# A recommendation tower in fp32: one more product reads its factor from PSUM, and the split and helper work is shared out anew

### What is the reference?

```python
e = jnp.stack([tbl_f[ids[:, f]] for f in range(32)], axis=1)      # (1024, 32, 64)
def _cin_layer(h, x0, W, b):
    z = jnp.einsum('bhd,bmd->bhmd', h, x0).reshape(bsz, H * M, d)
    return relu(jnp.einsum('bcd,oc->bod', z, W) + b[None, :, None])
out0 = _cin_layer(e, e, W0, b0)                                   # 128 maps
direct1 = _cin_layer(out0[:, :64], e, W1, b1)                     # 128 maps
z = jnp.sum(jnp.concatenate([out0[:, 64:], direct1], axis=1), axis=-1)
h = jnp.maximum(jnp.concatenate([z, dense_ctx], axis=1) @ W_top1 + b_top1, 0.0)
h = jnp.maximum(h @ W_top2 + b_top2, 0.0)
y = h @ W_top3
```

### What was edited?

Unit (1,3) takes its factor from PSUM in the middle steps: ScalarE copies it into the layer-1 accumulator of the block before, once pool1 has read that. pool1 is moved to the units (1,0) and (1,1), pool0 to (1,2) and (1,3). GpSimd takes far columns of (1,2) too, and reads its gather indices without a copy. Split banks go from 23 to 26 of 40 in a step. TensorE runs the split passes of (1,3) ahead of the whole banks of (0,0).

```diff
+COPY_LATE_AT = FULL_STEP.index((1, 3)) - 1
-SPLIT_COLS = {(0, 0): 4 * BANK, (1, 0): 5 * BANK, (1, 1): 9 * BANK // 2, (1, 2): 9 * BANK // 2, (1, 3): 5 * BANK}
-FAR_COLS = {(1, 0): 3 * BANK, (1, 3): 7 * BANK // 2}
+SPLIT_COLS = {(0, 0): 4 * BANK, (1, 0): 5 * BANK, (1, 1): 6 * BANK, (1, 2): 11 * BANK // 2, (1, 3): 11 * BANK // 2}
+FAR_COLS = {(1, 0): 7 * BANK // 2, (1, 2): 7 * BANK // 2, (1, 3): 7 * BANK // 2}
+NEAR, LATE = (1, 1), (1, 3)
...
+        late = [out1[1 - b][:, :].rearrange("p (t n) -> p t n", t=1) for b in range(2)]
... GpSimd: gather reads rows[:, 4 * k + s] in place of idx_now, pick() is gone
-                    gather(c + 4, j, 0, 1)
+                    gather(c + 4, j, 0, 2)
                 if is_far(c, (1, 0)):
                     far_low(at(c, j), *slots(c, 1), (1, 0))
                 if c + 4 < NB:
-                    gather(c + 4, j, 1, 4)
+                    gather(c + 4, j, 2, 4)
+                if is_far(c, (1, 2)):
+                    far_low(at(c, j), *slots(c, 3), (1, 2))
... VectorE, step
+                    elif x == LATE and 0 < c < NB - 1:
+                        dve.wait_ge(late_ready, k)
+                        product(sslot, late[b], rot[c % ROTS])
... TensorE, step
+                    if before and x[0] == 0:
+                        split_before()
                     if x[0] == 0 and c + 1 < DIRECT:
                         pairs(c + 1, acc, start=True)
                     elif x[0] == 0:
                         turn_pairs(k + 1)
...
                     whole_part(x, index, slot, sslot, acc)
-                    if before:
-                        kb, far = ...
-                        split_part(before[0], index - 1, before[2], before[3], before[1], ...)
+                    if before and x[0] == 1:
+                        split_before()
... ScalarE
+            def copy_late(k, b, nth):
+                h = LATE[1]
+                act.wait_ge(hid_loaded[b][h], nth * HID_DMAS[h] * 16)
+                act.wait_ge(sums1_ready, k)
+                nc.scalar.copy(late[b][:, 0, :], hid[b][:, h, :]).then_inc(late_ready, 1)
-            POOL1_AT = {1: (0, 7), 3: (7, 10), 4: (10, BS)}
+            POOL1_AT = {1: (0, 8), 2: (8, BS)}
-            POOL0_AT = {2: (0, 5), 3: (5, 11), 4: (11, BS)}
+            POOL0_AT = {3: (0, 8), 4: (8, BS)}
                     high_part(unit_index(k, pos), slot, sslot, x, is_far(c, x))
...
+                    if pos == COPY_LATE_AT and 0 < c < NB - 1:
+                        copy_late(k, b, nth_of(c, j, 2))
```

More of the change, by code:

```diff
@@ L50 @@
 COPY_HID_AT = L0_POS
+COPY_LATE_AT = FULL_STEP.index((1, 3)) - 1
 SPLIT_FROM = 1
 NS = NT - SPLIT_FROM
-SPLIT_COLS = {(0, 0): 4 * BANK, (1, 0): 5 * BANK, (1, 1): 9 * BANK // 2, (1, 2): 9 * BANK // 2, (1, 3): 5 * BANK}
-FAR_COLS = {(1, 0): 3 * BANK, (1, 3): 7 * BANK // 2}
-NEAR = (1, 1)
+SPLIT_COLS = {(0, 0): 4 * BANK, (1, 0): 5 * BANK, (1, 1): 6 * BANK, (1, 2): 11 * BANK // 2, (1, 3): 11 * BANK // 2}
+FAR_COLS = {(1, 0): 7 * BANK // 2, (1, 2): 7 * BANK // 2, (1, 3): 7 * BANK // 2}
+NEAR, LATE = (1, 1), (1, 3)
 def split_tiles(layer):
@@ L84, in is_far @@
 def is_far(c, x):
-    return x in FAR_COLS and c + (x == (1, NHT - 1)) < NB - 1
+    return x in FAR_COLS and (c > 0 or x != (1, 2)) and c + (x == (1, 3)) < NB - 1
+FARS = [(c, x) for c in range(NB) for x in FULL_STEP if is_far(c, x)]
 def fars(k, x):
-    return 2 * k + (1 if x == (1, 0) else 2)
+    return FARS.index((k, x)) + 1
 def slots(c, pos):
@@ L125, in build_tower @@
         rows = sb("rows", [P, NB * 4], i32)
-        idx_now = [sb(f"idx_now{g}", [P, 4], i32) for g in range(2)]
         gathered = [sb(f"gathered{g}", [P, 4 * D]) for g in range(2)]
@@ L194, in build_tower @@
         rows_ready = sem("rows_ready")
-        idx_ready = sem("idx_ready")
         gather_done = [sem(f"gather_done{g}") for g in range(2)]
@@ L210, in build_tower @@
         near_ready = sem("near_ready")
+        late_ready = sem("late_ready")
         first_loaded = sem("first_loaded")
@@ L411, in _ @@
                                     ALU.add).then_inc(rows_ready, 1)
-            def pick(k, g):
-                nc.gpsimd.tensor_copy(idx_now[g][:, :], rows[:, bass.ds(k * 4, 4)]).then_inc(idx_ready, 1)
             def gather(c, j, first=0, last=4):
@@ L421, in gather @@
                     wait(pool, store_done[g], (nth - 1) * 32)
[L422 to L425, removed]
                 for s in range(first, last):
@@ L428, in gather @@
                         out=gathered[g][:, s * D:(s + 1) * D], out_offset=None, in_=table,
-                        in_offset=bass.IndirectOffsetOnAxis(ap=idx_now[g][:, s:s + 1], axis=0),
+                        in_offset=bass.IndirectOffsetOnAxis(ap=rows[:, 4 * k + s:4 * k + s + 1], axis=0),
                     ).then_inc(gather_done[g], 16)
@@ L439, in _ @@
             pool.wait_ge(rows_ready, 1)
-            pick(0, 0)
             gather(0, None)
@@ L727, in step, with split_before @@
                     acc = out1[b] if x[0] == 1 else layer0_acc(c)
+                    def split_before():
+                        kb, far = (k - 1, is_far(c - 1, before[0])) if pos == 0 else (k, is_far(c, before[0]))
+                        split_part(before[0], index - 1, before[2], before[3], before[1],
+                                   fars(kb, before[0]) if far else None)
+                    if before and x[0] == 0:
+                        split_before()
                     if x[0] == 0 and c + 1 < DIRECT:
@@ L736, in step @@
                     whole_part(x, index, slot, sslot, acc)
-                    if before:
-                        kb, far = (k - 1, is_far(c - 1, before[0])) if pos == 0 else (k, is_far(c, before[0]))
-                        split_part(before[0], index - 1, before[2], before[3], before[1],
-                                   fars(kb, before[0]) if far else None)
+                    if before and x[0] == 1:
+                        split_before()
                     before = x, acc, slot, sslot
@@ L858, in step @@
                         pool1(k - 1, nb, *POOL1_AT[pos], unit_index(k, 0))
-                if order is LAST_STEP:
-                    pool1(k - 1, nb, *POOL1_AT[US - 1], unit_index(k, 0))
             steps(act, step)
```

### What did one profiled run look like?

The page is one execution under the profiler, slowest core; times in us unless marked ns, Lnnn a source line. Parts: engine busy times, 40 slices in busy tenths (PEclk is TensorE's granted clock), DMA queues, the critical chain, the costliest instruction groups (busy, mean ns, idle before and its releaser), DMA issues.

```text
span 2093.4 us, 23482 instructions
## 1 busy us (share of the span) xinstructions
PE 2055.0 (98%) x7116; PEld 1311.5 (63%) x7116; DVE 2027.9 (97%) x784; ACT 1590.7 (76%) x4938; POOL 1329.1 (63%) x450
## 2 busy tenths in 40 slices
PE   3999999999999999999999999999999999999999
PEld 1666666666666666666666666666666666666664
DVE  4999999999999999999999999999999999999992
ACT  2778778778778778778778778778778778778774
POOL 4667667667667667667667667667667667666210
PEclk9999999999999999999999999999999999999999
DMA  6787677777677677677777677777776677677640
GB/s 192 181 198 163 173 188 161 173 188 161 172 190 160 172 188 161 173 189 161 173 188 160 173 189 159 174 190 156 175 190 157 174 191 156 174 191 157 165 89 1
DMA packets 163520, 351.98 MB, mean 168 GB/s; under 512 B 24609, under 2 KB 84769, under 8 KB 163266
## 3 DMA queue, kind: packets, MB, share of 16 engines
q1 hardware_dynamic: 155202, 342.09, 68.1%
q0 software_dynamic: 8192, 8.40, 1.6%
HBM read 187.34 MB, written 12.59 MB: 96 GB/s over the span
## 4 chain that ended last, share of the span: by engine, by line
PE 92%; DVE 3%; issue 2%; DMA 1%; ACT 1%; POOL 1%; SPq 0%; DVEq 0%; POOLq 0%; ACTq 0%
PE out L594 89%; DVE prods L491 2%; PE out L667 1%; DVE low L518 1%; DMA gathered<-table,idx_now 1%; PE out L714 1%; POOL gathered L427 1%; DMA hid<-act 0%; ACT out L801 0%; PE out L703 0%; PE out L717 0%; PE out L696 0%; PE spare L703 0%; PE spare L696 0%; ACT prod_hi L763 0%
## 5 line engine op out<-in xcount | busy, mean ns | idle before, releaser
L594 PE MATMUL out<-prods,w_sb 128*128 128x512 f32 (+1 forms) x2304 | 998.9, 574 | 33.3 <-DVE prods L499 21.2
L436 POOL TENSOR_TENSOR low<-prods,prod_hi 128x1536 fp32r<-128x1536 f32 x125 | 474.3, 3794 | 605.6 <-ACT prod_hi L763 605.6
L491 DVE TENSOR_TENSOR prods<-rot,hid 128x4096 f32<-128x4096 f32 x193 | 851.2, 4410 | 5.2 <-DMA hid<-act 5.2
L427 POOL DMA_INDIRECT gathered<-table,idx_now x256 | 785.7, 3069 | 60.0 <-issue 53.0
L594 PEld LDWEIGHTS out<-prods,w_sb 128*128 128x128 f32 x2304 | 433.2, 190 | 433.0 <-issue 361.3
L518 DVE TENSOR_TENSOR low<-prods,prod_hi 128x2304 fp32r<-128x2304 f32 (+3 forms) x320 | 630.8, 1972 | 2.1 <-ACT prod_hi L765 2.0
L765 ACT CAST prod_hi<-prods 128x2304 fp32r<-128x2304 f32 (+3 forms) x320 | 515.9, 1612 | 139.3 <-PE out L594 103.9
L594 PE MATMUL out<-prod_hi,w_hi 128*128 128x512 f32 (+1 forms) x1536 | 616.7, 469 | 3.0 <-DVE low L518 2.8
L491 DVE TENSOR_TENSOR prods<-rot,spare 128x4096 f32<-128x4096 f32 x126 | 555.2, 4406 | 5.4 <-ACT spare L777 5.4
L594 PE MATMUL out<-low,w_hi 128*128 128x512 f32 (+1 forms) x1536 | 489.3, 386 | 0.0
L763 ACT CAST prod_hi<-prods 128x1536 fp32r<-128x1536 f32 x125 | 197.2, 1578 | 302.9 <-PE out L594 300.2
(11 more groups left out here) (54 smaller groups left out, 513.6 us busy)
## 6 DMA issues: line engine op xcount, KB each, us to landing
rot<-xs SPq DMA_DIRECT2D x256, 512.0 KB, 7.3
hid<-act SPq DMA_DIRECT2D x128, 512.0 KB, 7.8
hid<-act SPq DMA_DIRECT2D x256, 256.0 KB, 7.7
base<-xs SPq DMA_DIRECT2D x64, 512.0 KB, 6.3
xs<-gathered SPq DMA_DIRECT2D x64, 128.0 KB, 7.0
stack<-turn_hi SPq DMA_DIRECT2D x124, 64.0 KB
stack<-turn_lo SPq DMA_DIRECT2D x124, 64.0 KB
gathered<-table,idx_now POOLq DMA_INDIRECT x256, 7.5
```

Of the source, the lines that this page charges most:

```text
L427: nc.gpsimd.indirect_dma_start(out=gathered[g][:, s * D:(s + 1) * D], out_offset=None, in_=table, in_offset=bass.IndirectOffsetOnAxis(ap=i ...
L436: nc.gpsimd.tensor_tensor(low_prod[sslot][:, c], split_prod[sslot][:, c], prod_hi[slot][:, c].bitcast(fp32), ALU.subtract).then_inc(far_lo ...
L491: nc.vector.tensor_tensor(prod[sslot], tiles[:, :, :], factor.to_broadcast([P, NT, N]), ALU.mult).then_inc(prod_ready, 1)
L594: return nc.tensor.matmul(acc[:, at_col:at_col + z.shape[-1]], w, z, start=start, stop=stop)
```

### How long did it take before?

| what | value |
|---|---|
| median of three runs | 2095.41 us (2094.63 to 2095.56) |
| profiled execution | 2095.21 us, span 2093.4 us |
| PE busy | 2055.0 us (98%) |
| DVE busy | 2027.9 us (97%) |
| ACT busy | 1590.7 us (76%) |
| POOL busy | 1329.1 us (63%) |
| one copy of 128x1024 to PSUM on ACT (L777) | 1.01 us |
| one low part of 128x1024 on DVE (L518) | 1.42 us |
| ACT's idle time ahead of the far high parts (L763), ended by PE | 300.2 us in 123 waits |

### What did the forecast say?

A ring of waits through VectorE, TensorE and ScalarE was to bound the kernel, closing in about 35.6 us, 4.2 more than before in each of 62 steps: 260 us. The forecast was 2345 us, likely between 2265 and 2385.

### Faster or slower?

Change in run time: +18.2%.

The changed kernel takes 2476.19 us against 2095.43 us of the kernel before, median against median: 1.1817 times as long, 95% interval 1.1797 to 1.1838, or 380.8 us more. Its profiled execution has a span of 2472.0 us.

The account below looks back on a forecast made before the run.

Parts of the forecast that it names:

- the late copy: ScalarE's new copy for (1,3) lets its product start only 25.7 us after the product of (0,0); VectorE ready near 22.
- the queue: ScalarE in order: high part 2.7 us, base copy 1.0, relu0 1.1, half pool1 2.7, high part 2.6, new copy 1.0.
- the two products and the low part between them: VectorE's product of (1,3), low part of (1,2) and product of (0,0): 4.4, 1.2 and 4.4 us.
- 260 us over the kernel before: The step takes about 35.6 us, 4.2 more than before, in 62 steps: 260 us.
- the start of the queue: ScalarE waits for TensorE's split passes of (0,0) before the high part of (1,1): 14.4 us after the product of (0,0).
- the ring: Waits tied by the change through VectorE, TensorE and ScalarE, closing in about 35.6 us a step.
- The order of the split passes: After VectorE's low part of (1,3), TensorE runs its split passes, then whole banks of (0,0): within 7.03 and 5.37 us.
- The other side: Late copy done in time, VectorE's shorter work sets the step near 30.9 us: about 2062 us; chance of faster 0.07.
- the expected 0.6 us a step: VectorE loses a bank's low part net, which takes about 0.6 us off its work in a step.

### Why was the prediction right in direction and short in size?

The forecast was 2345 us in a range of 2265 to 2385; the kernel takes 2476.19, slower as forecast, but by 381 us and not by 250.

**The main cause.** The change closes a ring of waits through VectorE, GpSimd and ScalarE. ScalarE copies the factor of (1,3) into PSUM last in a queue that begins when the product of (1,1) is ready: the high part of (1,1), the base copy (the factor of (0,0)), relu0 (bias and relu on the maps of layer 0), half of pool1, the high part of (1,2), then the copy, 10.8 us in all. The product of (1,3) waits for it 2.4 us in each of 62 steps, and VectorE's work of the next step comes behind that product. The queue also begins late, since VectorE's low part of the turned pairs (128x128), ahead of the product of (1,1), is held by GpSimd and takes 4.06 us in place of 0.28. The step goes from 31.45 to 37.50 us. With pool1 moved to unit (1,0) and the copy moved to stand right behind the high part of (1,1), the wait was gone and the kernel took 2320.4 us; with the held operation moved out of the way as well, it took 2177.7 us, so these two account for 298.5 of the 381 us.

**Right: the late copy.** The forecast had the late copy done 25.7 us after the product of (0,0) and VectorE waiting for it; measured, it is done 27.4 us after (1056.9 to 1084.3). Two stretches behind the start of ScalarE's queue held: 10.8 us for the queue, where the forecast's 25.7 leaves 11.3 (the parts that it lists add up to 11.1), and 9.9 us for the two products and the low part between them, where 10.0 were reckoned. Its 260 us over the kernel before make 2355; it named 2345, ten less, and didn't say why.

**Wrong: the start of the queue.** The step that failed is that ScalarE waits for the split passes of (0,0) before the high part of (1,1), near 14.4 us after the product of (0,0), so that the ring runs through TensorE. Those passes ended near there, at about 14.9. But the product of (1,1) came later, at 16.6 us, since VectorE's low part of the turned pairs took 4.06 us and not 0.28. ScalarE waited for VectorE, VectorE for GpSimd, and TensorE was not in the ring (ScalarE's waits of this kind for VectorE's product come to 358.0 us, in 68 waits). The forecast left that operation at its old length. Before the change it ran ahead of GpSimd's subtraction for (1,0), because ScalarE, waiting for the split passes of (1,3), was late with the high part that GpSimd needs (timeline of the kernel before):

```profile
1062.59 1.47 ACT L763 CAST prod_hi<-prods 128x1536 fp32r<-128x1536 f32 x1 [3.89 <-PE out L594]
1062.78 0.28 DVE L476 TENSOR_TENSOR turn_lo<-turn,turn_hi 128x128 fp32r<-128x128 f32 x1
...
1064.14 3.51 POOL L436 TENSOR_TENSOR low<-prods,prod_hi 128x1536 fp32r<-128x1536 f32 x1 [7.19 <-ACT prod_hi L763]
```

With the split passes of (1,3) first ScalarE is early, GpSimd starts 0.3 us before the small operation (1064.81 and 1065.13), and VectorE is held until GpSimd is done. 16.6 less 14.9 us is 1.7 a step, about 105 of the 131 us that the forecast was short. The same hold made VectorE itself late: it was ready for the product of (1,3) 25.0 us after the product of (0,0), where the forecast had 22, so its wait for the copy is 2.4 us and not the 3.7 that the forecast implies.

By the Trainium skill, "SBUF — State Buffer", section "Who interferes with whom", a VectorE instruction with two SBUF inputs contends with a GpSimd instruction that reads SBUF, because its second input comes through a read interface that the two engines share; the order of issue decides which of the two blocks. The trace agrees: GpSimd's subtraction started first, and the held operation ended 0.14 us after it.

**The hold alone isn't the cause.** With only that operation moved ahead, it took 0.28 us and the kernel still took 2460.3 us. TensorE's path to the start of the queue is nearly as long (14.9 us in the changed kernel, where the held one has 16.6), and VectorE's wait for the late copy grew to 3.2 us. TensorE then idled 3.17 us ahead of the banks of (1,3), and ran them at a granted clock of 0.50, in 4.1 us in place of 2.1. So that run's step was 37.28 us, and most of what the move could save went to the clock: a step of the run in which the clock stayed full lasted 35.79 us, 1.7 less than the changed kernel's. TensorE was busy 2192.3 us in that run, and 2051.2 for the same work in the kernel with both edits.

**The order of the split passes.** With only the old order put back the kernel took 2343.1 us: the low part of the turned pairs was at 0.28 us again, and the late copy stayed late. Another operation, VectorE's low part of (1,0), then took 2.36 us in place of 0.99 beside GpSimd's subtraction; VectorE waited 1.98 us for the copy further on in the step looked at, so this didn't set the step. The forecast counted the order as part of the ring, which the 133 us bear out, and missed that it also sets when GpSimd starts.

**The other side.** The forecast's way to a faster kernel, 2062 us with the late copy in time, didn't come about even where the copy was in time and the hold gone: 2177.7 us. VectorE then waited 83.6 us in all for TensorE, which stood idle for the low part of (1,3) at the start of the step (0.92 of 1.34 us in the step looked at), and that low part was stretched from 1.22 to 1.82 us beside GpSimd's subtraction. VectorE's busy time, 2026.5 us, was no shorter than the 2027.9 before: the expected 0.6 us a step are as much as that hold. That this wait makes the 82 us left over the kernel before is read from the trace; no run takes it away, and the old split order with both edits wasn't tried.

### What carries over to other kernels?

Where two engines are both nearly full, the busy sums don't tell what moving work will bring; write the ring of waits through all the in-order queues, and look where a new copy stands in its queue, with everything ahead of it. When an engine is made earlier, ask which instruction of another engine it will now meet: an operation of 0.28 us became 4.06 because GpSimd began 0.3 us before it. Paths of nearly the same length hide each other, so repairing one alone (15.9 us for the held operation, 155.8 for the late copy) says little of what repairing both gives (298.5 us).

### What did the runs show of the hardware that was not expected?

A held VectorE instruction shows no idle time ahead of it: the hold is in its duration, 4.06 us for 128x128, and the view of waits names no releaser. The products that read one operand from PSUM weren't stretched: in the changed kernel the one at 1084.41, which started while GpSimd's subtraction ran from 1082.53 to 1086.63, took 4.42 us, and the one at 1069.12, with no subtraction beside it, 4.41.

TensorE's granted clock fell to 0.50, its level of 1.2 GHz in place of 2.4, after idle times of 3.17 us where only the low part of the turned pairs was moved ahead. The length of the idle time alone didn't tell: in the same run the banks behind 3.41 us (at 439.20) ran at 1.00. With only the old split order put back, the banks of (1,3) had 1.94 us of idle time ahead of them in each of two steps; the stretch behind it ran at 0.66 over five microseconds in one (1065.6), and at 1.00 in the next (1102.09).
